# Reordering operand splits, mixture steps and one down product around the hand-over from layer 0 to layer 1

## What was changed

Five edits of order or of engine; what is computed stays the same. T4's low part of step 1 goes from DVE to GpSimd, ahead of the split of a weight set. In iterations 41 and 44 the first down product of block 11 goes ahead of P1. In iterations 40 and 42 step 2 of a mixture goes behind three other DVE operations, next to step 3. ScalarE's `scaled(2)` goes behind the 21 activation. For step 44, B21 is cast at the end of iteration 42, no longer in 43, and GpSimd makes its low part ahead of T4's sum.

```diff
-    LOW_DVE = [[X_T2, X_T3, X_T1, X_T4], [X_B11, X_B21, X_T2, X_T1, X_B22], [X_T3, X_T4], [X_T2, X_T3, X_B22]]
-    LOW_POOL = [[], [X_T3, X_T4], [X_B11, X_B21, X_T1, X_B22, X_T2],
+    LOW_DVE = [[X_T2, X_T3, X_T1], [X_B11, X_B21, X_T2, X_T1, X_B22], [X_T3, X_T4], [X_T2, X_T3, X_B22]]
+    LOW_POOL = [[X_T4], [X_T3, X_T4], [X_B11, X_B21, X_T1, X_B22, X_T2],
                 [X_B11, X_T1, X_B21, X_T4]]
+        LATE_22 = [41, 44]
# gpsimd
                     if (it == 0 or it > 4) and it != L1_STEP + 1:
                         weight_sums(*UP_SPLIT[it])
+                    if it == 0:
+                        x_low(0, X_T4)
                     up_low(*UP_SPLIT[it])
                     x_sum(3, X_T3)
+                    x_low(3, X_B21)
                     x_sum(3, X_T4)
-                    x_low(3, X_B21)
                     x_low(3, X_T4)
# tensor
-                up(it + 1, "P1")
-                if it == 40:
-                    gate_second(1)
-                down(it, "11", 0)
+                if it in LATE_22:
+                    down(it, "11", 0)
+                    up(it + 1, "P1")
+                else:
+                    up(it + 1, "P1")
+                    if it == 40:
+                        gate_second(1)
+                    down(it, "11", 0)
                 up(it + 1, "P6")
# scalar
                 if it == 43:
-                    x_highs(3, X_B21, X_T4)
+                    x_highs(3, X_T4)
                     high(s, "22")
-                if it == 41:
-                    scaled(2)
                 if it == 41:
+                    scaled(2)
                     third(1, 3)
                 if it == 42:
-                    x_highs(3, X_T2, X_T3, X_B22)
+                    x_highs(3, X_T2, X_T3, X_B22, X_B21)
# vector
-                if it == 0:
-                    x_lows(0, X_T4)
                     total(s, "21")
-                if it == 40:
-                    mixture(1, 0, 2)
-                if it == 42:
-                    mixture(1, 3, 2)
                 if s < NS:
                     low(s, "22")
                 if it == 40:
-                    mixture(1, 0, 3)
+                    mixture(1, 0, 2, 3)
                 if it == 42:
-                    mixture(1, 3, 3)
+                    mixture(1, 3, 2, 3)
                     x_lows(3, X_T2, X_T3)
```

## What the kernel has to compute

```python
s_i = relu(x @ share_wi[i]) @ share_wo[i]                   # i = 0, 1, 2
out_a = relu(x @ expert_wi[idx_a]) @ expert_wo[idx_a]       # idx_b = idx_a + 1
expert_out = out_a * wa + out_b * wb
gi = concat([expert_out[:, 0], s0[:, 0], s1[:, 0], s2[:, 0]])
g = softmax(relu(gi @ gate_w1) @ gate_w2)
x1 = x + expert_out * g[:, 0] + s0 * g[:, 1] + s1 * g[:, 2] + s2 * g[:, 3]
h = gelu(x1 @ fc1_w.T + fc1_b)
y = x1 + concat([h @ fc2_w.T + fc2_b, h @ experts_w[indices].T + experts_b])
```

## Where the time went without the edit

| what | value |
|---|---|
| time, median of 3 | 510.93 us (510.43 to 510.96) |
| profiled execution, time / span | 510.86 us / 509.1 us |
| PE busy | 501.8 us (99%), 2305 matmuls |
| DVE / ACT / POOL busy | 350.7 (69%) / 252.1 (50%) / 211.2 (41%) us |
| granted TensorE clock | full in all 40 slices |
| a DVE sum (L1207) / hidden low part (L1215) | 698 / 683 ns |
| an ACT high part (L947) | 600 ns |

### Profiler output for the unedited kernel

How to read it: one execution, slowest core, us unless ns; L and a number is a source line. 1 busy time by engine, 2 the same in 40 slices (tenths; PEclk the granted TensorE clock), 3 DMA queues, 4 the chain that set the end, 5 groups by cost and what they waited for, 6 DMA issues and landing times.

```text
span 509.1 us, 7015 instructions
## 1 busy us (share of the span) xinstructions
PE 501.8 (99%) x2305; PEld 417.0 (82%) x2305; DVE 350.7 (69%) x549; ACT 252.1 (50%) x431; POOL 211.2 (41%) x235
## 2 busy tenths in 40 slices
PE   8999999999999999999999999999999999999997
PEld 7787888888888888888888888888888888787996
DVE  3989575666566666575677465767767568987884
ACT  5655434532433454444433343455464567986742
POOL 3887034530014445544542002375876662663000
PEclk9999999999999999999999999999999999999999
DMA  7864201242322433333111012416341340000167
GB/s 242 170 176 159 84 21 42 83 82 63 73 95 76 110 124 80 109 82 104 42 63 41 0 76 93 141 44 227 111 155 47 103 175 12 0 1 1 24 103 206
DMA packets 78488, 46.35 MB, mean 91 GB/s; under 512 B 50548, under 2 KB 70004, under 8 KB 78452
## 3 DMA queue, kind: packets, MB, share of 16 engines
q1 hardware_dynamic: 78036, 45.52, 30.6%
q10 hardware_dynamic: 416, 0.39, 0.3%
HBM read 32.00 MB, written 13.89 MB: 90 GB/s over the span
## 4 chain that ended last, share of the span: by engine, by line
PE 86%; DVE 3%; ACT 2%; issue 1%; POOL 0%; DVEq 0%; ACTq 0%
PE out_ps L689 14%; PE out_ps L690 14%; PE out_ps L691 14%; PE up_ps L689 14%; PE up_ps L690 13%; PE up_ps L691 13%; PE out_ps L783 1%; PE out_ps L781 1%; PE out_ps L784 1%; DVE hid_lo L1218 1%; DVE up_ps L1207 1%; ACT up_ps L940 1%; ACT hid_hi L949 0%; DVE u L1207 0%; DVE mix L1232 0%
## 5 line engine op out<-in xcount | busy, mean ns | idle before, releaser
L947 ACT ACTIVATE hid_hi<-up_ps 128x512 fp32r<-128x512 f32 x159 | 95.3, 600 | 130.7 <-DVE up_ps L1207 99.1
L579 POOL TENSOR_TENSOR wu_lo<-stage_up,wu_hi 128x896 fp32r<-128x896 f32 x32 | 68.4, 2139 | 197.0 <-ACT wu_hi L957 197.0
L689 PE MATMUL out_ps<-hid_hi,wd_hi 128*128 128x512 f32 x352 | 137.5, 391 | 0.5 <-POOL wd_lo L585 0.5
L691 PE MATMUL out_ps<-hid_hi,wd_lo 128*128 128x512 f32 x352 | 137.1, 389 | 0.0
L690 PE MATMUL out_ps<-hid_lo,wd_hi 128*128 128x512 f32 x352 | 137.0, 389 | 0.0
L1207 DVE TENSOR_TENSOR up_ps<-up_ps,u 128x512 f32<-128x512 f32 x141 | 98.3, 698 | 54.1 <-PE up_ps L691 50.0
L689 PE MATMUL up_ps<-x_hi,wu_hi 128*128 128x512 f32 x329 | 129.0, 392 | 1.8 <-POOL x_lo L615 1.1
L690 PE MATMUL up_ps<-x_lo,wu_hi 128*128 128x512 f32 x329 | 128.3, 390 | 0.0
L691 PE MATMUL up_ps<-x_hi,wu_lo 128*128 128x512 f32 x329 | 128.1, 389 | 0.0
L1215 DVE SCALAR_TENSOR_TENSOR hid_lo<-up_ps,hid_hi 128x512 fp32r<-128x512 f32 x159 | 108.5, 683 | 24.1 <-ACT hid_hi L947 24.0
L689 PEld LDWEIGHTS out_ps<-hid_hi,wd_hi 128*128 128x128 f32 x352 | 66.1, 188 | 14.5 <-POOL wd_lo L585 0.9
(11 more groups left out here) (140 smaller groups left out, 423.3 us busy)
## 6 DMA issues: line engine op xcount, KB each, us to landing
held_share<-spill SPq DMA_DIRECT2D x12, 512.0 KB, 2.8
stage_up<-in_L_cond_expert_wi_dram SPq DMA_DIRECT2D x32, 128.0 KB, 2.8
stage_dn<-in_L_cond_expert_wo_dram SPq DMA_DIRECT2D x16, 256.0 KB, 3.0
stage_dn<-in_L_cond_share_wo_dram SPq DMA_DIRECT2D x12, 256.0 KB, 4.3
back<-held_share SPq DMA_DIRECT2D x12, 256.0 KB, 3.6
stage_up<-in_L_cond_share_wi_dram SPq DMA_DIRECT2D x22, 128.0 KB, 3.8
spill<-held_share SPq DMA_DIRECT2D x6, 256.0 KB, 3.7
mix<-in_x_dram SPq DMA_DIRECT2D x4, 256.0 KB, 3.0
```

The lines of the kernel that those rows point to most:

```text
L579: pool.tensor_tensor(wu_lo[:, j, :, :], stage_up[:, j, 1:8, :], wu_hi[:, j, :, :].bitcast(f32), ALU.subtract).then_inc(wu_ready, 1)
L689: pe.matmul(ps, hi_w, hi_m, start=start, stop=False, skip_group_check=True)
L691: return pe.matmul(ps, lo_w, hi_m, start=False, stop=stop, skip_group_check=True)
L947: act.activation(dst, src, ACT.Relu).then_inc(hi_done, 1)
```

## Measured

Change in run time: -0.26%.

The changed kernel takes 509.29 us (median of 12 runs, 509.08 to 510.52), against 510.75 us before, measured beside it (510.43 to 510.97): a ratio of 0.9974, 95% interval 0.9967 to 0.9982. The profiled execution has a span of 507.5 us instead of 509.1. TensorE's busy time shows none of it.

A forecast was written before the change was run, and what follows sets the result against it. TensorE, busy 99% of the span, was taken to set the time. Gains of 1.48 + 0.59 + 0.65 + 0.3, less 0.6 + 0.3 given back and 0.4, made 1.7 us: 509.2 us, range 508.2 to 510.6.

The forecast's parts named there:

- The wait for B21: Before P2 of step 44, TensorE waits for GpSimd's low part of B21; casting and splitting it earlier wins 1.48 us.
- All four stops aimed at: TensorE's idle stretches before weight loads, 0.67, 0.65, 1.48 and 0.59 us, together 3.39 us or 0.7% of the time.
- The two operations that take the last pass's outputs out on the DVE: Takings-out of 1.40 us between B22's low part and U3: U3 ends near 463.9, P4 waits about 0.6 us.
- The down product ahead of P1: Fills the 0.59 us gap, and the 0.65 us gap together with the mixture step moved behind the low part.
- The 0.65 us gap at P1 of step 42: Filled by the down product together with the mixture step moved behind the low part, winning 0.65 us.
- 0.3 us at P6 of step 44: Given back: lows of T2 and T3 come some 0.3 us later, so the 0.15 us gap before P6 grows by that.
- 0.4 on the mixture chain: Deducted from the gain: 0.4 us for passes that only close up on waits of the mixture chain.
- T4's low part on GpSimd: At the start, taking it off the DVE brings block 22's low part only about 0.3 us earlier.
- The way to slower: ScalarE's in-order copy and activation wait behind casts; T4 and block 22 come about 1.5 us late: 512.0 us, slower 0.08.

## Looking back

### Why the prediction was right, and where its terms were off

The forecast was 509.2 us, range 508.2 to 510.6, and faster; measured were 509.29 us and a ratio of 0.9974 (0.9967 to 0.9982). The gain of 1.46 us in the medians stands against 1.7 forecast. Below, "the late stretch" is all behind one product of step 25, from which each trace is counted, since the starts differ by up to 0.5 us from trace to trace; a stop "by the starts" is the delay of a product's passes against the dense rhythm of 0.2265 us a pass.

The main cause is the early low part of B21. Before, TensorE stood still for 1.33 us before the product P2 of step 44, waiting for GpSimd's split of B21, which itself waited for a cast that ScalarE took behind the P1 copy and the 12 activation. The change casts B21 right behind its mixture, the low part ends 1.84 us earlier in the trace (1.57 when counted from step 25), and the stop is 0.01 us. With this move alone the kernel before took 509.41 us against 510.54, and 1.06 of the 1.25 us that the whole change gains in the late stretch were there.

Term by term:

- The wait for B21 was named rightly, but sized at 1.48 us, the idle time of the weight loads. By the starts of the passes it was 1.33. All four stops aimed at were overstated that way: 3.39 us as idle, 2.81 by the starts (0.52, 0.51, 1.33, 0.45).
- The two operations that take the last pass's outputs out on the DVE were expected to make U3 end near 463.9 us and to give back 0.6 us at P4: wrong in place and size. U3 ended at 463.16, and P4, at 463.38, and P3 waited for nothing. The forecast had left out that the low parts of T2 and T3 ahead of them on the DVE would take 1.28 us instead of 2.38, as T4's sum no longer ran beside them on GpSimd; the sum U2, which had started right behind them, then started 0.39 us earlier, counted from step 25. Had they taken 2.38 us again, U2 would have begun some 0.45 us later and U3 ended near 463.6, 0.2 us behind the time that P4 started: an estimate from these rows, not a run. What cost the takings-out did have came further on: U3 started late, the chain of sums and low parts behind it too, and P6 of step 45 waited 0.45 us for the low part of block 21. With these two operations cut to one of their 512 columns, which leaves part of the result out, the kernel took 508.97 us, and the late stretch gained 0.33 us more.
- The down product ahead of P1 was to fill the 0.59 us gap at P1 of step 45: wrong. It moved the wait from P1 to P6 of that step. With P1 ahead again in both iterations the late stretch lost only 0.14 us (509.51 us).
- The 0.65 us gap at P1 of step 42 did close (0.51 to 0.00 by the starts), and with the swap taken out it stayed at 0.10, so the moved mixture step closes most of it, not the swap.
- That gain was expected to be lost again further on, 0.3 us at P6 of step 44, for later low parts of T2 and T3, and 0.4 on the mixture chain. It was, at one place: P6 of step 44 stops 0.39 us for the low part of T2. The low parts came only 0.06 us later, counted from step 25; it was P6 that was wanted 0.33 us earlier. With the mixture step behind the low parts, the DVE ended the mixture of the last block at the same moment as with B21's move alone (within 0.02 us, both counted from the same product of step 25), though TensorE was 0.4 us ahead there.
- T4's low part on GpSimd was expected to bring 0.3 us at the start; the stop before P1 of step 2 fell from 0.52 to 0.36, so 0.16. The four traces of kernels with that move have 0.36 each; the two without it have 0.52 and 0.50.
- The way to slower, 512.0 us, was that ScalarE's order would make T4 and block 22 come 1.5 us late. It did not: T4's low part ended at 462.73 us, 0.65 before P4 started, and P1 of step 45, which waits for block 22, stopped for 0.02.

So the nearness of the sum is partly luck, as its errors pulled against each other: gains of 3.02 us were forecast and 2.42 measured by the starts, returns of 1.3 and 0.81, and the largest return was counted at P4 but came at P6 of the next step. ScalarE's later `scaled(2)` has no term in the forecast, and what it is worth alone was not measured.

The edits do not add. B21's move alone gained 1.06 us in the late stretch and all the others without it gained 0.61 (509.79 us), 1.67 together against 1.25. Without B21's move, the 0.37 us won in iterations 40 and 41 lasted past P2, because ScalarE's cast of B21 follows TensorE's P1 and came forward with it; with B21's move P2 had no stop left, and what was won upstream ended at the wait for T2.

Not tried: B21's early cast without the new order on GpSimd, so how the main gain splits between the two is not shown. Counted from the product of step 25, T4's sum ended at 198.03 us before; a split of 1.27 us behind it would end at 199.30, some 0.6 us later than B21's low part did after (198.68), and about 0.1 us after P2 started there (199.22). By this estimate the early cast does most of it.

### What to carry to other kernels

When one engine is busy throughout, price a stop by the starts of its instructions against the dense rhythm, not by the idle time that a row prints beside a prefetched load. A late operand is often late in the queue of the engine that casts it: look at what releases the releaser (here ScalarE's order, two steps ahead of TensorE) before reordering the last one. And where a reorder fills one wait, follow the same chain to its next consumer, since putting one product ahead moved a wait of 0.45 us from P1 to P6 and won only about 0.14 us.

### What the runs showed of the hardware

The two low parts of T2 and T3 on the DVE took 2.38 us together while GpSimd ran T4's sum (1.68 us), and 1.28 us where GpSimd ran B21's split instead, which began during the second of them; that split then took 1.62 us, and 1.27 us before. The DVE's low part of B22 took 1.10 us before, beside B21's split, and 1.18 us after, beside T4's sum, against 0.64 us for each of the two that were not held up. All of these read two operands from SBUF. The Trainium skill ("SBUF — State Buffer", section SBUF: two separate sides) states that a DVE operation with two SBUF inputs and a GpSimd operation that reads SBUF take a shared pair of ports in turn, each for its whole length; the traces agree, with 1.10 us lost on the DVE in the one order and 0.35 us on GpSimd in the other. That the two low parts thereby ended over 1 us earlier was not in the forecast. No run separates what it is worth, but the sums U2 and U3 follow them on the DVE, and U3 set the pace of the wait of 0.45 us at P6 of step 45.
